# Another order of the first four and last five sequences on four engines of a layer kernel

**Trace summary.** The page is one execution under the profiler, slowest core; times in us unless marked ns, Lnnn a source line. Parts: engine busy times, 40 slices in busy tenths (PEclk is TensorE's granted clock), DMA queues, the critical chain, the costliest instruction groups (busy, mean ns, idle before and its releaser), DMA issues.

```text
span 290.5 us, 7413 instructions
## 1 busy us (share of the span) xinstructions
PE 269.1 (93%) x2381; PEld 204.9 (71%) x2381; DVE 235.3 (81%) x893; ACT 238.3 (82%) x576; POOL 177.2 (61%) x300
## 2 busy tenths in 40 slices
PE   7868879999999999999999999999999999887791
PEld 6466747777777777877777777778787777665471
DVE  0868568998988898889899888888888988987654
ACT  3344388899998989898999989898989999996770
POOL 3001265676858676776767685767767676868522
PEclk9979799999999999999999999999999999999997
DMA  4602011103030303021030304030211201010101
GB/s 106 208 15 67 8 38 36 39 1 111 1 111 1 111 0 106 7 70 40 19 96 1 111 0 112 0 112 1 79 31 43 71 2 38 0 38 1 37 25 49
DMA packets 20694, 14.11 MB, mean 49 GB/s; under 512 B 1456, under 2 KB 18352, under 8 KB 20656
## 3 DMA queue, kind: packets, MB, share of 16 engines
q1 hardware_dynamic: 20224, 13.25, 15.8%
q10 hardware_dynamic: 432, 0.39, 0.4%
HBM read 9.45 MB, written 4.19 MB: 47 GB/s over the span
## 4 chain that ended last, share of the span: by engine, by line
PE 77%; ACT 4%; DVE 4%; POOL 3%; issue 3%; POOLq 0%; DVEq 0%; ACTq 0%
PE bank_h L1363 18%; PE bank_y L1379 15%; PE bank_o L1320 11%; PE bank_s L1309 11%; PE bank_y L1388 5%; PE bank_a L1278 4%; PE bank_b L1347 2%; PE bank_b L1292 2%; PE bank_a L1292 2%; PE bank_o L1327 2%; PE bank_b L1338 2%; POOL r_parts L314 1%; PE bank_a L1388 1%; ACT r_parts L568 1%; PE bank_s L1363 1%
## 5 line engine op out<-in xcount | busy, mean ns | idle before, releaser
L314 POOL TENSOR_TENSOR r_parts<-r,r_parts 128x512 f16<-128x512 f32 x75 | 86.0, 1164 | 5.5 <-ACT r_parts L568 5.4
L1363 PE MATMUL bank_h<-x1T,up_parts 128*128 128x512 f16 x276 | 74.4, 379 | 0.2 <-ACT g_sb L558 0.2
L1379 PEld LDWEIGHTS bank_y<-down_parts,r_parts 128*128 128x128 f16 x900 | 55.0, 98 | 22.4 <-POOL r_parts L314 9.3
L1379 PE MATMUL bank_y<-down_parts,r_parts 128*128 128x128 f16 x900 | 62.7, 219 | 2.3 <-POOL r_parts L314 2.3
L566 ACT ACTIVATE r<-g_sb 128x512 f32<-128x512 f32 x75 | 47.1, 628 | 2.8 <-DVE g_sb L858 2.8
L568 ACT ACTIVATE r_parts<-g_sb 128x512 f16<-128x512 f32 x75 | 46.6, 622 | 0.0
L858 DVE SCALAR_TENSOR_TENSOR g_sb<-bank_h,rootT 128x512 f32<-128x512 f32 x60 | 41.2, 688 | 6.3 <-ACT rootT L544 3.8
L1320 PEld LDWEIGHTS bank_o<-vn,probsT 128*128 128x128 f32 x320 | 41.1, 205 | 6.8 <-DVE vn L891 3.2
L1320 PE MATMUL bank_o<-vn,probsT 128*128 128x128 f32 x320 | 41.7, 290 | 3.9 <-DVE vn L891 2.4
L502 ACT ACTIVATE probsT<-bank_s,shift 128x512 f32<-128x512 f32 (+3 forms) x60 | 31.2, 522 | 12.3 <-DVE shift L881 12.3
L1309 PE MATMUL bank_s<-xT,wT 128*128 128x512 f32 (+3 forms) x112 | 40.7, 448 | 0.0
(11 more groups left out here) (144 smaller groups left out, 501.1 us busy)
## 6 DMA issues: line engine op xcount, KB each, us to landing
x_sb<-X SPq DMA_DIRECT2D x16, 256.0 KB, 2.7
xT<-XT SPq DMA_DIRECT2D x15, 256.0 KB, 2.9
out<-z_out SPq DMA_DIRECT2D x15, 256.0 KB, 2.4
up_sb<-up SPq DMA_DIRECT2D x1, 384.0 KB, 3.6
down_sb<-down SPq DMA_DIRECT2D x1, 384.0 KB, 4.1
xT<-XT ACTq DMA_DIRECT2D x1, 256.0 KB, 3.1
out<-z_out SPq DMA_DIRECT2D x2, 128.0 KB, 1.8
wk_sb<-Wk ACTq DMA_DIRECT2D x1, 64.0 KB, 2.0
```

The source lines that it names most:

```text
L314: pool.tensor_tensor(r2_parts[i % NSLOT][:, LO], r2[b % 3][:], r2_parts[i % NSLOT][:, HI], ALU.subtract)\
L1363: last = pe.matmul(up_bank(q, b)[:], up_parts[:, w, b], x1T[q.par][:, x], start=(n == 0), stop=(n == 2))
L1379: last = pe.matmul(bank_y[:, t * E:(t + 1) * E], r2_parts[i % NSLOT][:, r, t * P:(t + 1) * P], down_parts[:, w, i], start=(b == 0 and t == ...
```

**Old kernel.**

| what | before |
|---|---|
| time, median of three | 291.97 us |
| the profiled execution | 292.27 us |
| its span in the profile | 290.5 us |
| TensorE busy (matmul) | 269.1 us, 93% |
| ScalarE busy | 238.3 us, 82% |
| VectorE busy | 235.3 us, 81% |
| GpSimd busy | 177.2 us, 61% |
| mean granted TensorE clock | 0.982 of full |

**Reference program.**

```python
q, k, v = X @ Wq.T + bq, X @ Wk.T + bk, X @ Wv.T + bv      # X is (16, 512, 128)
scores = where(j > i, -inf, q @ k.T / sqrt(128))
x = layernorm(X + softmax(scores, axis=-2) @ v)

logits = x @ gate_weight.T                                  # 8 experts
s = sigmoid(logits)
# 2 groups of 4: keep the group with the larger sum of its two best (s + gate_bias),
# take the two best experts in it; cw = their s, normalised, times 2.5
r2 = relu(x @ up_weights) ** 2                              # (tokens, 8, 64)
routed = einsum('tei,ehi,te->th', r2, down_weights, cw)
shared = relu(x @ shared_up.T) ** 2 @ shared_down.T         # 256 wide
out = layernorm(x + routed + shared)
```

**Patch.** The lists of TensorE, VectorE, ScalarE and GpSimd for the first four and the last five sequences are put in another order. The steps themselves, their waits and `step` for the middle are the same, and so is the number of the dummies: 16 in the head's first group and 30 later ones, which stood in one group and now stand in five places. In the head, the preparation of the weights stands later among the steps (the largest element of the downs, the low parts of the ups, the whole downs). The diff, cut to the head of three engines and to the main moves of the tail:

```diff
 # ScalarE, head
+            keep_bias_products()
             keep_projection(s[0])
-            keep_bias_products()
             exponentials(s[0], 0)
             exponentials(s[0], 1)
             exponentials(s[0], 2)
+            keep_projection(s[1])
             exponentials(s[0], 3)
             high_ups()
             high_downs()
-            scale_whole_downs()
-            keep_projection(s[1])
             exponentials(s[1], 0)
             exponentials(s[1], 1)
+            exponentials(s[1], 2)
+            lay_mask(s[2], 0)
+            exponentials(s[1], 3)
+            scale_whole_downs()
             keep_x1T_high(s[0])
-            exponentials(s[1], 2)
-            exponentials(s[1], 3)
+            keep_projection(s[2])
             gate_exponential(s[0])
...
 # VectorE, head
             keep_values(s[0], 0)
+            key_max(s[0], 0)
             largest_ups()
-            largest_downs()
-            key_max(s[0], 0)
             key_shift(s[0], 0)
             key_max(s[0], 1)
+            largest_downs()
+            keep_values(s[0], 1)
+            key_max(s[0], 2)
             reduce_largest()
             key_shift(s[0], 1)
-            keep_values(s[0], 1)
-            key_max(s[0], 2)
+            key_shift(s[0], 2)
             key_max(s[0], 3)
-            key_shift(s[0], 2)
+            over_largest()
             key_shift(s[0], 3)
-            over_largest()
             split_gate()
             invert_sums(s[0])
             scale_first_values()
-            low_ups()
+            key_max(s[1], 0)
+            keep_values(s[1], 0)
+            key_shift(s[1], 0)
             low_downs()
             attended(s[0])
+            keep_values(s[1], 1)
             y_sums(s[0])
             y_statistics(s[0])
-            keep_values(s[1], 0)
-            key_max(s[1], 0)
-            key_shift(s[1], 0)
-            normalise_y(s[0])
             key_max(s[1], 1)
+            key_max(s[1], 2)
             key_shift(s[1], 1)
-            keep_values(s[1], 1)
-            key_max(s[1], 2)
             key_max(s[1], 3)
             key_shift(s[1], 2)
-            keep_x1T_low(s[0])
+            normalise_y(s[0])
             key_shift(s[1], 3)
             invert_sums(s[1])
+            keep_x1T_low(s[0])
+            low_ups()
             route_link(s[0], 0)
...
 # TensorE, head
             project(s[0])
+            values(s[0], 0)
+            scores(s[0], 0)
+            scores(s[0], 1)
+            values(s[0], 1)
+            scores(s[0], 2)
             keep_warm(6)
-            values(s[0], 0)
-            values(s[0], 1)
-            scores(s[0], 0)
+            keep_warm(10)
+            scores(s[0], 3)
             turn_largest()
-            scores(s[0], 1)
-            keep_warm(10)
-            scores(s[0], 2)
-            scores(s[0], 3)
+            project(s[1])
             spread_largest()
-            project(s[1])
+            scores(s[1], 0)
+            values(s[1], 0)
             attend(s[0])
-            values(s[1], 0)
-            scores(s[1], 0)
-            scores(s[1], 1)
             values(s[1], 1)
             keep_warm_later(6)
+            scores(s[1], 1)
             keep_warm_later(6)
-            keep_warm_later(6)
-            keep_warm_later(6)
-            keep_warm_later(6)
-            turn_x1(s[0])
             scores(s[1], 2)
             scores(s[1], 3)
+            turn_x1(s[0])
+            keep_warm_later(6)
             project(s[2])
             gate_logits(s[0])
             attend(s[1])
+            values(s[2], 0)
             up_block(s[0], 0)
-            values(s[2], 0)
+            values(s[2], 1)
+            keep_warm_later(6)
             up_block(s[0], 1)
-            values(s[2], 1)
             scores(s[2], 0)
             scores(s[2], 1)
+            project(s[3])
             up_block(s[0], 2)
+            keep_warm_later(6)
             turn_x1(s[1])
...
 # GpSimd, tail
+            low_part(s[SEQ - 2], 3)
             rank_differences(s[SEQ - 1])
-            low_part(s[SEQ - 2], 3)
             low_part(s[SEQ - 2], 4)
...
 # TensorE, end of the tail
             up_block(s[SEQ - 1], 2)
+            up_block(s[SEQ - 1], 3)
+            up_block(s[SEQ - 1], 4)
             down_block(s[SEQ - 2], 5)
-            up_block(s[SEQ - 1], 3)
+            up_block(s[SEQ - 1], 5)
             turn_root(s[SEQ - 1])
             down_block(s[SEQ - 1], 0)
             down_block(s[SEQ - 1], 1)
-            up_block(s[SEQ - 1], 4)
             down_block(s[SEQ - 1], 2)
-            up_block(s[SEQ - 1], 5)
             down_block(s[SEQ - 1], 3)
```

More of the change, by code:

```diff
@@ L389, in _ @@
             rank_differences(s[0])
+            routing_weight(s[0])
             y_rstd(s[1])
-            routing_weight(s[0])
             root_of_weight(s[0])
@@ L407, in _ @@
             scale_values(s[3])
+            low_part(s[1], 3)
             rank_differences(s[2])
-            low_part(s[1], 3)
             low_part(s[1], 4)
@@ L433, in _ @@
             scale_values(s[SEQ - 1])
+            low_part(s[SEQ - 3], 3)
             rank_differences(s[SEQ - 2])
-            low_part(s[SEQ - 3], 3)
             low_part(s[SEQ - 3], 4)
@@ L604, in _ @@
             high_downs()
-            scale_whole_downs()
-            keep_projection(s[1])
             exponentials(s[1], 0)
             exponentials(s[1], 1)
+            exponentials(s[1], 2)
+            lay_mask(s[2], 0)
+            exponentials(s[1], 3)
+            scale_whole_downs()
             keep_x1T_high(s[0])
-            exponentials(s[1], 2)
-            exponentials(s[1], 3)
+            keep_projection(s[2])
             gate_exponential(s[0])
-            keep_projection(s[2])
-            lay_mask(s[2], 0)
             shared_relu(s[0], 0)
@@ L618, in _ @@
             square(s[0], 0)
+            guess_root(s[0])
             square(s[0], 1)
-            guess_root(s[0])
             exponentials(s[2], 0)
+            spread_root(s[0])
             lay_mask(s[2], 2)
-            spread_root(s[0])
             exponentials(s[2], 1)
@@ L631, in _ @@
             gate_exponential(s[1])
+            keep_projection(s[3])
+            lay_mask(s[3], 0)
             square(s[0], 3)
             square(s[0], 4)
-            keep_projection(s[3])
+            lay_mask(s[3], 1)
             square(s[0], 5)
-            lay_mask(s[3], 0)
             shared_relu(s[1], 0)
-            lay_mask(s[3], 1)
+            exponentials(s[3], 0)
             shared_relu(s[1], 1)
+            guess_root(s[1])
+            lay_mask(s[3], 2)
             square(s[1], 0)
+            spread_root(s[1])
             square(s[1], 1)
[L642 to L645, removed]
+            keep_rootT(s[1])
             exponentials(s[3], 1)
-            keep_rootT(s[1])
+            keep_x1T_high(s[2])
             lay_mask(s[3], 3)
-            keep_x1T_high(s[2])
             square(s[1], 2)
@@ L653, in _ @@
             gate_exponential(s[2])
+            normalise_z(s[0])
             square(s[1], 3)
-            normalise_z(s[0])
             square(s[1], 4)
@@ L659, in _ @@
                 step(s[k], s[k - 1], s[k - 2], s[k - 3])
+            square(s[SEQ - 5], 5)
             keep_projection(s[SEQ - 2])
-            square(s[SEQ - 5], 5)
+            shared_relu(s[SEQ - 4], 0)
             lay_mask(s[SEQ - 2], 0)
-            shared_relu(s[SEQ - 4], 0)
             lay_mask(s[SEQ - 2], 1)
+            square(s[SEQ - 4], 0)
             shared_relu(s[SEQ - 4], 1)
-            square(s[SEQ - 4], 0)
             square(s[SEQ - 4], 1)
@@ L674, in _ @@
             keep_rootT(s[SEQ - 4])
+            keep_x1T_high(s[SEQ - 3])
             lay_mask(s[SEQ - 2], 3)
-            keep_x1T_high(s[SEQ - 3])
+            exponentials(s[SEQ - 2], 2)
             square(s[SEQ - 4], 2)
-            exponentials(s[SEQ - 2], 2)
             exponentials(s[SEQ - 2], 3)
@@ L681, in _ @@
             square(s[SEQ - 4], 3)
+            keep_projection(s[SEQ - 1])
+            lay_mask(s[SEQ - 1], 0)
             normalise_z(s[SEQ - 5])
+            lay_mask(s[SEQ - 1], 1)
             square(s[SEQ - 4], 4)
-            keep_projection(s[SEQ - 1])
+            shared_relu(s[SEQ - 3], 0)
             square(s[SEQ - 4], 5)
-            lay_mask(s[SEQ - 1], 0)
-            shared_relu(s[SEQ - 3], 0)
-            lay_mask(s[SEQ - 1], 1)
             shared_relu(s[SEQ - 3], 1)
             square(s[SEQ - 3], 0)
+            guess_root(s[SEQ - 3])
             square(s[SEQ - 3], 1)
-            guess_root(s[SEQ - 3])
+            spread_root(s[SEQ - 3])
             exponentials(s[SEQ - 1], 0)
             lay_mask(s[SEQ - 1], 2)
-            spread_root(s[SEQ - 3])
+            keep_rootT(s[SEQ - 3])
             exponentials(s[SEQ - 1], 1)
-            keep_rootT(s[SEQ - 3])
+            keep_x1T_high(s[SEQ - 2])
             lay_mask(s[SEQ - 1], 3)
-            keep_x1T_high(s[SEQ - 2])
             square(s[SEQ - 3], 2)
@@ L705, in _ @@
```

(176 more changed lines are left out.)

**Effect.** New time over old: 0.9862, so faster.

The kernel after takes 287.98 us, the median of four runs (286.84 to 288.80), against 291.97 us before (four runs, 291.23 to 292.59): a ratio of 0.9862, with a 95% interval of 0.9813 to 0.9911. Measured a second time it took 288.83 us (six runs, 287.13 to 288.99) against 291.13 us (15 runs): 0.9897, 0.9867 to 0.9928. The profiled execution took 288.76 us, with a span of 286.9 us where that of before had 290.5 us.

The account below looks back on a forecast made before the run. TensorE was taken to bound the middle and to wait at both ends; 3 to 4 us from the head and 1.5 to 2 us from the tail, about 5.3 us off 291.97, gave 286.7 us, between 282.8 and 290.4.

Parts of the forecast that it names:

- Where the change acts: Whole kernel: TensorE is busy without a gap in the long middle, left alone; the change acts only at both ends.
- The order of VectorE's steps between the first two attentions: Head: the second attention's inverse sums (`prob_inv`, 28.97 us before) come 2 to 3 us earlier, routing of sequence 0 likewise.
- The price ahead of the first attention: Head: the first attention gains nothing; delayed shifts on VectorE may start it 0.5 us later.
- The clock: Head: about 3.4 us lost to half rate in the first two attentions; one of them may run at full clock.
- The step that failed: Head, the first four sequences: a gain counted at 3 to 4 us in all.
- The tail: From 230 us on: 1.5 to 2 us gained of 5.6 us of TensorE waits.
- The up blocks ahead of the last root transposition: Tail: the last four up blocks go ahead, taking two of 0.65 us off what follows the last root transpose.
- The wait for GpSimd's low parts: Tail: TensorE waits 2.3 us for these; they go ahead of the rank differences, as part of the tail's gain.
- The 6 us of statistics and store behind the last matmul: End of the kernel, behind the last matmul: these 6 us stay.
- The rival named in the prediction: Later first attention, split dummies causing a third half-rate stretch of 1.7 us, tail gain eaten: 293.5 us; slower given 0.08.

**Why the prediction was right, and where it was off.**

The main cause first. The larger part of the gain, about 2.2 us by the medians, is TensorE's clock in the head (the steps of the first four sequences): the first two attentions no longer run at half rate. The evidence is the kernel before with 66 dummies in front of these two attentions and nothing reordered, which took 289.27 us against 291.49 us (ratio 0.9957, 0.9918 to 0.9996, which by itself stands for 1.3 us); with the tail's new order besides, it took 288.05 us against 288.83 us for the whole change on the same chip. The profiled executions say the same. Some begin with a first projection of 1.10 us, others with one of 2.05 us; between those with 1.10 us, the way from this projection to the fourth attention is 58.3 us before, 55.0 us with the dummies and 54.4 us with the new order of the head, so of 3.9 us the clock alone brings 3.3. The other part, 1.35 us, is the tail: its new order alone took 290.14 us against 291.49 us (ratio 0.9962, 0.9927 to 0.9998). From the fourth attention to the end of the span it is 226.8 to 226.9 us in all three traces with the old tail and 225.5 to 225.6 us in all five with the new one.

*Where the change acts.* The forecast was that TensorE bounds the middle and the change pays only at the ends. So it was: from the fourth attention to that of the last sequence, which holds the middle and the beginning of the tail, it is 190.2 us before (63.62 to 253.79) and 190.4 us after (61.41 to 251.83).

*The order of VectorE's steps between the first two attentions.* The forecast was that the inverse sums for the second attention come 2 to 3 us earlier, and the routing of the first sequence likewise. With the new order in the head alone, in an execution that began like that of before, the sums came at 26.45 us instead of 28.97 us. Counted from the start of the matmuls behind the first attention they came after 5.7 us instead of 8.2 us; with the old order and filled gaps it was still 8.2 us, so this part is the order's, not the clock's. The time from those matmuls to the second attention fell from 9.6 to 7.6 us. That step held for the sums. It failed for the routing, which began only 0.4 us earlier (28.85 us for 29.21 us).

*The price ahead of the first attention.* The forecast allowed 0.5 us. Between two executions that both began with a first projection of 2.05 us, the old head started this attention at 19.02 us and the new one at 19.89 us: 0.9 us. And in the trace of the new head alone, where the clock fell on the score that now stands ahead of it, it started at 18.32 us although its operand was ready at 17.0 us. So of the 2 us between the attentions less than 1 us was left: from the first projection to the fourth attention the new head took 54.4 us, the old one with filled gaps 55.0 us.

*The clock.* The forecast had about 3.4 us lost to the two slow attentions and hoped for one of them back. In the traces both came back, 4.13 and 4.04 us becoming 2.50 and 2.48 us. After idle times of 2.42 and 1.49 us the granted clock had gone to 0.50, which is 1.2 GHz; with 40 and 26 dummies in these gaps it stayed at 1.00. The Trainium skill, "TensorE: Matmul & The Clock Gate", in its section "What's actually happening", has the throttled clock as the default from which activity releases the array, and these numbers agree.

*The step that failed* is the size of the head, 3 to 4 us, which was read off one execution. In traces that began alike the new head was indeed 3.9 and 4.4 us shorter, which is in part luck: two attentions came back to the full clock instead of one, and the order brought less behind its price than was counted. By the medians the new head alone took only 2.3 us off (289.23 us against 291.49 us). The profiled execution of the kernel before was one of its long ones: its span was 290.5 us, while the median of 43 later executions is 289.3 us, and 36 of them are shorter. From the fourth attention to the end of the span all traces with the old tail agree within 0.2 us, so as far as the traces tell, these 1.2 us lie in the head. The profiled execution of the new head alone, in turn, was a short one (286.7 us, where the median of its ten is 287.4 us). So the two profiles laid side by side show more than ordinary executions gain. What an ordinary execution of the kernel before was spared, a slow stretch or a wait, is not shown, as the later ones have no timeline. Their mean granted clock hints at the clock (0.982 in the profiled execution, 0.987 or 0.988 in 33 of the 43), but it also counts the time behind the last matmul, where the half rate cost between 0.5 and 1.8 us of full clock in the traces, so it can't tell how many slow attentions there were.

*The tail.* The forecast was 1.5 to 2 us of the 5.6 us of waits; it was 1.35 us in the medians, 1.4 us in the traces, and the waits, with a small one the forecast left out, fell from 5.8 to 4.4 us, above all because those for the transposed norm `x1T`, 1.3 us, are gone. The up blocks ahead of the last root transposition did what was said: from its start to the end of the last matmul it is 6.7 us instead of 7.5 us (274.08 to 280.74, 276.83 to 284.36), the two blocks of 0.65 us less a new wait of 0.38 us for ScalarE's square. The wait for GpSimd's low parts was expected to shrink and did not (2.3 to 2.0 us): one low part went ahead of the rank differences, but the next still stands behind them, and TensorE waits 1.7 us for that one alone. The 6 us of statistics and store behind the last matmul stayed, as forecast (284.4 to 290.5, 280.7 to 286.9).

The rival named in the prediction, a third half-rate stretch from split dummies, did not come. The profile of the change shows full clock in every slice of the head, and that of the new head alone has one slow stretch, in a new place, where the kernel before has two.

**What to carry to other kernels.**

Where a matmul group on the critical chain takes 1.6 times what its like takes later, look at the idle time ahead of it before reordering anything: two lines of dummies in such gaps brought about as much here as a new order of the head on four engines. If a gap cannot be closed, work that nobody waits for, put right behind it, can take the slow stretch. It is not free: here the first attention then stood 1.3 us behind its ready operand. And do not take a loss read off one profile as the loss of every run; lay the spans of all runs beside it. The mean granted clock helps less, as it also counts the time behind the last matmul.

**What the runs showed of the hardware that was not expected.**

The start of the same list of TensorE instructions has two forms. In some executions the first projection took 1.10 us, in others 2.05 us, and then matmuls stayed at half rate until about 13 us: with the old head this moved everything behind by 2.2 us (16.80 to 19.02 us for the first attention). The Trainium skill, "TensorE: Matmul & The Clock Gate", in the section "What's actually happening", calls the cold start run-variable; the traces agree, with 1.10 and 2.05 us for one instruction pair. Why some executions stay slow for so long, though TensorE worked almost without a gap from 1.04 us on, was not tried and stays open.

That slow start does not show in the granted clock: the page of the change has 9 in every slice, and a mean of 0.998, for an execution whose first 13 us ran at half rate by the durations. Read durations there, not the clock row.

A short gap was enough for the clock to fall: 1.39 us of idle time, after a stretch with waits, stood ahead of the score that took 2.07 us instead of 1.12 us, in the trace of the new head alone, where the granted clock was 0.50 from 17 to 18 us. Yet with 1.39 us at the same place in the change's own profile the clock held at 1.00.
